# Transposes of x and of two weights by transposing DMAs, and a plain first group in a two-level matmul GLU kernel

**Profile.** How to read it: one execution, slowest core, us unless ns; L and a number is a source line. 1 busy time by engine, 2 the same in 40 slices (tenths; PEclk the granted TensorE clock), 3 DMA queues, 4 the chain that set the end, 5 groups by cost and what they waited for, 6 DMA issues and landing times.

```text
span 1547.1 us, 32209 instructions
## 1 busy us (share of the span) xinstructions
PE 1490.2 (96%) x12435; PEld 1235.4 (80%) x12466; DVE 1029.8 (67%) x1370; ACT 740.5 (48%) x1267; POOL 358.5 (23%) x477
## 2 busy tenths in 40 slices
PE   5778899999999999999999999999999999999997
PEld 3667787887878788787878888787888878788883
DVE  6678686665756666575757656576666657567566
ACT  4466563553535355353535535354553535454342
POOL 3464222212122221212222211222221122222000
PEclk9899999999999999999999999999999999999999
DMA  6244653635345363544446353543636454453523
GB/s 218 98 153 159 230 207 103 201 134 171 137 151 172 106 207 125 172 140 154 163 115 208 117 175 146 151 157 120 201 118 182 149 147 152 129 191 110 183 104 82
DMA packets 53369, 237.35 MB, mean 153 GB/s; under 512 B 6560, under 2 KB 7136, under 8 KB 35808
## 3 DMA queue, kind: packets, MB, share of 16 engines
q1 hardware_dynamic: 53216, 235.20, 46.6%
HBM read 207.91 MB, written 27.26 MB: 152 GB/s over the span
## 4 chain that ended last, share of the span: by engine, by line
PE 87%; issue 5%; POOL 5%; DVE 1%; ACT 1%; DMA 1%; DVEq 0%; SPq 0%; POOLq 0%; ACTq 0%
PE banks L1115 71%; PE banks L1248 13%; PE banks L1081 3%; POOL stage L431 1%; POOL tmpw L438 1%; POOL stage L442 1%; POOL tmpw L448 1%; POOL tmpw L445 1%; POOL hT L470 1%; DMA stage<-in_L_cond_down_w_dram 1%; PE banks L1306 0%; ACT xin L525 0%; DVE h L823 0%; DMA h<-in_cond_dram 0%; DVE wmax L766 0%
## 5 line engine op out<-in xcount | busy, mean ns | idle before, releaser
L1115 PE MATMUL banks<-hT,wwin 128*128 128x256 f16 x7680 | 876.4, 273 | 7.1 <-ACT tcd L590 4.1
L1115 PEld LDWEIGHTS banks<-hT,wwin 128*128 128x128 f16 x7680 | 751.9, 98 | 96.5 <-issue 6.4
L1115 PE MATMUL banks<-hT,wres 128*128 128x256 f16 x3072 | 364.4, 276 | 2.7 <-POOL hT L470 2.2
L1115 PEld LDWEIGHTS banks<-hT,wres 128*128 128x128 f16 x3072 | 303.2, 99 | 44.2 <-issue 5.1
L805 DVE TENSOR_TENSOR tcd<-banks,tcd 128x512 f32<-128x512 f32 x128 | 88.5, 691 | 203.1 <-PE banks L1115 202.8
L1248 PE MATMUL banks<-tern,q 128*128 128x512 bf16 x930 | 210.5, 379 | 1.6
L456 POOL TENSOR_TENSOR s3b<-a 128x256 f32<-128x256 f32 x30 | 23.7, 789 | 795.6 <-DVE a L792 795.6
L833 DVE TENSOR_TENSOR runmax<-tcd,runmax 128x1024 f32<-128x1024 f32 x112 | 141.7, 1265 | 93.7 <-ACT tcd L585 93.7
L1248 PEld LDWEIGHTS banks<-tern,q 128*128 128x128 bf16 x960 | 94.0, 98 | 103.3
L559 ACT COPY ta<-banks 128x512 f32<-128x512 f32 x128 | 74.8, 584 | 212.4 <-PE banks L1115 212.4
L602 ACT ACTIVATE tcd<-banks,unscale 128x512 f32<-128x512 f32 x128 | 87.9, 687 | 167.3 <-PE banks L1115 167.3
(11 more groups left out here) (112 smaller groups left out, 975.8 us busy)
## 6 DMA issues: line engine op xcount, KB each, us to landing
wwin<-ws_scratch SPq DMA_DIRECT2D x120, 1280.0 KB, 5.7
xres<-in_x_dram SPq DMA_DIRECT2D x68, 256.0 KB, 6.6
out_dram<-xres SPq DMA_DIRECT2D x128, 128.0 KB, 2.3
xin<-in_x_dram SPq DMA_DIRECT2D x60, 256.0 KB, 6.5
ws_scratch<-wwin SPq DMA_DIRECT2D x8, 1280.0 KB, 5.4
stage<-in_L_cond_up_w_dram SPq DMA_DIRECT2D x16, 512.0 KB, 4.7
q<-in_L_cond_down_w_dram SPq DMA_DIRECT2D x4, 1024.0 KB, 9.8
stage<-in_L_cond_down_w_dram SPq DMA_DIRECT2D x4, 1024.0 KB, 9.0
```

The source lines that it names most:

```text
L1115: last = pe.matmul(ps[:, jj * TH:(jj + 1) * TH], wtile(u, b, w_part, jj, k), hT[:, par, b, a_part, k, :], start=fresh and first, stop=jj = ...
```

**Starting point.**

| what | before |
|---|---|
| median of three runs | 1549.07 us |
| profiled execution | 1548.88 us, span 1547.1 us |
| TensorE busy (matmul) | 1490.2 us, 96% |
| VectorE, ScalarE, GpSimd busy | 1029.8, 740.5, 358.5 us |
| DMA moved | 237.35 MB, mean 153 GB/s |
| chain that ended last | TensorE 87%, issue 5%, GpSimd 5%, DMA 1% |

**Reference program.**

```python
def act_quant(x):
    scale = 127.0 / jnp.clip(jnp.max(jnp.abs(x), axis=-1, keepdims=True), 1e-05, None)
    return jnp.clip(jnp.round(x * scale), -128.0, 127.0) / scale
def weight_quant(w):
    scale = 1.0 / jnp.clip(jnp.mean(jnp.abs(w)), 1e-05, None)
    return jnp.clip(jnp.round(w * scale), -1.0, 1.0) / scale
scale = cond @ norm_w.T + 1.0                      # (64, 512)
ms = jnp.mean(x * x, axis=-1, keepdims=True)
h = x * (scale[:, None, :] * jax.lax.rsqrt(ms + EPS))
val, gate = jnp.split(h @ up_w.T, 2, axis=-1)      # up_w (4096, 512)
h = val * jax.nn.gelu(gate, approximate=False)
y = act_quant(h) @ weight_quant(down_w).T          # down_w (512, 2048)
return y + x
```

**Patch.** The normalised and scaled x of the later groups, the rows of the up weight (all blocks of units 1 to 7, the four combined ones of unit 0) and the ternary down weight are no longer transposed on TensorE. They are split into fp16 halves in row order in SBUF, and transposing DMAs, all issued from SyncE's queue, write the transposed halves. x gets its batch scale in row order, from a small DRAM scratch. ScalarE now scales the gate rows too. The first group multiplies the four plain weight blocks with 512-column matmuls into four PSUM banks a unit, instead of the seven products; the combined blocks are still made and stored for the later groups. The other groups' products stay, and the counters of their units begin at group 1.

```diff
+
+A11, A12, A22, S3, S1, S2, S4 = range(7)
+A21 = S1
+V1, V2, T2, T3, T1, T4, G2, G1 = range(8)
+
+RAW_ORDER = (G1, G2, V1, V2)
+T_ORDER = (T3, T1, T2, T4)
...
+            def turn_first(g, p, par):
+                e = xpair(g, p)
+                if isinstance(g, int) and g == 2:
+                    sp.wait_ge(value0_ready, 2 * NU)
+                if not isinstance(g, int) or g > 2:
+                    sp.wait_ge(p3_ready, NU * g - 2 * NU)
+                sp.wait_ge(lo_ready, 4 * e + 2)
+                src = xs[:, 0:3, :, :].rearrange("p k a n -> p (k a n)")
+                sp.dma_start_transpose(turned_x(par, p, 0, 3), src).then_inc(a_turned, 16)
+
+            def turn_sums(g, p, par):
+                e = xpair(g, p)
+                sp.wait_ge(lo_ready, 4 * e + 4)
+                src = xs[:, :, :, :].rearrange("p k a n -> p (k a n)")
+                sp.dma_start_transpose(turned_x(par, p, 3, 7), src).then_inc(s_turned, 16)
...
+            def turn_block(c, b, j):
+
+                if c > 1 and b not in (V1, V2):
+                    sp.wait_ge(value0_ready, 2 * c - 2)
+                    if b != G1:
+                        sp.wait_ge(ws_stored[c % 2], 16 * (c // 2))
+                dst = wblock(c, b).rearrange("p (k n) -> p k n", n=P)
+                sp.dma_start_transpose(dst, ring(j)).then_inc(raw_turned[j % RING], 16)
+
+            def turn_raw(c):
+                for i, b in enumerate(RAW_ORDER):
+                    sp.wait_ge(wlo_ready, raw_low(c, i))
+                    turn_block(c, b, raw_at(c, i))
+
+            def turn_t(c):
+                for i, b in enumerate(T_ORDER):
+                    if b == T4:
+                        sp.wait_ge(t4lo_ready, c + 1)
+                    else:
+                        sp.wait_ge(wlo_ready, t_low(c, i))
+                    turn_block(c, b, t_at(c, i))
...
+            def wait_turned(j):
+                sp.wait_ge(raw_turned[j % RING], 16 * (j // RING + 1))
 
...
             for c in range(NU):
-                    sp.wait_ge(asum_ready, c - 3)
+                if c == 1:
+                    store_weights(0)
                 if c + 1 < NU:
+                    turn_raw(c + 1)
+                if c == 0:
+                    turn_t(0)
+                else:
+                    store_weights(c)
+                if c + 2 < NU:
+                    sp.wait_ge(t4lo_ready, c + 1)
...
+                if 3 <= u < 7:
+                    t = u - 3
+                    sp.wait_ge(vb_ready, t + 1)
+                    if t < 2:
+                        sp.dma_start(raw[:, t, :], downw_t[t + 2]).then_inc(raw_loaded[t], 16)
+                    sp.wait_ge(vmin_ready, t + 1)
+                    dst = tern[:, :].rearrange("p (k d) -> p k d", k=NF)[:, :, t * P:(t + 1) * P]
+                    sp.dma_start_transpose(dst, vb).then_inc(down_turned, 16)
+                if u == 4:
...
+            def high_rows(g, p):
+
+                e = xpair(g, p)
+                act.wait_ge(a_ready, 2 * e + 2)
+                if not isinstance(g, int) or g > 1 or p > 0:
+                    act.wait_ge(s_turned, 16 * e)
+                act.copy(xs[:, 0:2, 0, :], xin[:, 0, :].rearrange("p (k n) -> p k n", k=2)).then_inc(hi_ready, 1)
+                act.copy(xs[:, 2, 0, :], xin[:, 1, TH:D]).then_inc(hi_ready, 1)
+
+            def high_sums(g, p):
+                e = xpair(g, p)
+                act.wait_ge(a_turned, 16 * e + 16)
+                for i in range(2):
+                    act.wait_ge(s_ready, 4 * e + 2 + 2 * i)
+                    act.copy(xs[:, 2 * i:2 * i + 2, 0, :], ssum[:, 2 * i:2 * i + 2, :]).then_inc(hi_ready, 1)
...
+            def block_high(c, b, j):
+                if j >= RING:
+                    act.wait_ge(raw_turned[j % RING], 16 * (j // RING))
+                act.copy(two(ring_half(j, 0)), wsource(c, b)).then_inc(whi_ready, 1)
+
+            def raw_high(c):
+                act.wait_ge(wgate_scaled, c + 1)
+                act.wait_ge(wval_scaled, c + 1)
+                for i, b in enumerate(RAW_ORDER):
+                    block_high(c, b, raw_at(c, i))
+
+            def t_high(c, i):
+                act.wait_ge(t_made, 4 * c + i + 1)
+                block_high(c, T_ORDER[i], t_at(c, i))
...
+            def block_low(c, b, j):
+                dve.wait_ge(whi_ready, j + 1)
+                dve.tensor_tensor(two(ring_half(j, 1)), wsource(c, b), two(ring_half(j, 0)),
                                   ALU.subtract).then_inc(wlo_ready, 1)
...
+            def glu0(c, j):
+                dve.wait_ge(gelu0_ready, 2 * c + j + 1)
+                at = (2 * c + j) * NT
+                dve.scalar_tensor_tensor(out=h[:, at:at + NT], in0=banks[:, 4 * (c % 2) + j, :],
+                                         scalar=unscale[:, c, 0:1], in1=ta[:, j, :], op0=ALU.mult,
...
             def scale_tile(g, p, half):
-                m = g * TG + 2 * p + half
-                dve.wait_ge(xT_ready, m + 1)
-                if half == 0 and (not isinstance(g, int) or g > 1 or p > 0):
-                    dve.wait_ge(lo_ready, 14 * g + 7 * p)
-                dst = a2 if half else a1
-                dve.tensor_tensor(dst[:, :, :].rearrange("p k (b t) -> p k b t", b=2),
-                                  xT_ps.rearrange("p (k b t) -> p k b t", k=KD, b=2),
-                                  batch_scale(g * TG + 2 * p), ALU.mult).then_inc(hs_ready, 1)
+
+                if half == 0:
+                    dve.wait_ge(rstd_ready, g * TG + 2 * p + 2)
+                    dve.wait_ge(sc_loaded[p], 32 * g)
+                w = xin[:, half, :]
+                dve.scalar_tensor_tensor(out=w, in0=w, scalar=rstd[:, 2 * p + half:2 * p + half + 1],
+                                         in1=sc[:, p, :], op0=ALU.mult, op1=ALU.mult).then_inc(a_ready, 1)
...
-            def turn_x(g, p, half):
-                m = g * TG + 2 * p + half
-                pe.wait_ge(xn_ready, m + 1)
-                pe.wait_ge(hs_ready, m)
-                for k in range(KD):
-                    last = turn(xT_ps[:, k * P:(k + 1) * P], xin[:, half, k * P:(k + 1) * P], ident[:, :])
-                last.then_inc(xT_ready, 1)
...
+            def plain_tile(c, j, half, wa, wb):
+
+                ps = banks[:, 4 * (c % 2) + 2 * half + j, :]
+                for b, ops in ((wa, slice(A11, A21 + 1, A21)), (wb, slice(A12, A22 + 1))):
                     for k in range(2):
+            def plain_unit(c):
+                for j in range(2):
+                    if j == 0:
+                        if c == 0:
+                            pe.wait_ge(wlo0_ready, 4)
+                        else:
+                            wait_turned(raw_at(c, 0))
+                            wait_turned(raw_at(c, 1))
+                    plain_tile(c, j, 1, G1, G2).then_inc(gate0_ready, 1)
+                    if c > 1:
+                        pe.wait_ge(h0_ready, 2 * c - 4 + j + 1)
+                    if j == 0 and c > 0:
+                        wait_turned(raw_at(c, 2))
+                        wait_turned(raw_at(c, 3))
+                    plain_tile(c, j, 0, V1, V2).then_inc(value0_ready, 1)
...
-            def turn_down(t):
...
+            pe.wait_ge(lo0_ready, KD)
+            for c in range(NU):
+                if c == 1:
+                    pe.wait_ge(wlo0_ready, 4)
+                plain_unit(c)
+            pe.wait_ge(h0_ready, 2 * NU - 2)
             for u in range(NU):
-                unit(0, u, 0, True, preparing=True)
-            for u in range(NU):
-                unit(1, u, 1, True, special=True)
+                unit(1, u, 1, special=True)
```

More of the change, by code:

```diff
@@ L155, in bass_bitlinear_glu_kernel @@
         xin_loaded = sem("xin_loaded")
+        scale_stored = sem("scale_stored")
+        sc_loaded = [sem("sc_loaded0"), sem("sc_loaded1")]
+        raw_turned = [sem(f"raw_turned{i}") for i in range(RING)]
+        a_turned = sem("a_turned")
+        s_turned = sem("s_turned")
+        down_turned = sem("down_turned")
         xres_loaded = [sem("xres_loaded0"), sem("xres_loaded1")]
@@ L253, in wslot, with ring, ring_half, raw_at @@
             return wwin[:, s * STREAM * BLK:(s + 1) * STREAM * BLK]
-        def operand(par, k, part, p):
-            return hT[:, par, k, part, :, p * P:(p + 1) * P]
+        def ring(j):
+            return early[:, (j % RING) * BLK:(j % RING + 1) * BLK]
+        def ring_half(j, part):
+            return ring(j)[:, part * 512:(part + 1) * 512]
+        def raw_at(c, i):
+            return i if c == 1 else 12 + 8 * (c - 2) + i
+        def t_at(c, i):
+            return 4 + 4 * c + i if c < 2 else 16 + 8 * (c - 2) + i
+        def raw_low(c, i):
+            return i + 1 if c == 1 else 10 + 7 * (c - 2) + i + 1
+        def t_low(c, i):
+            return 4 + 3 * c + i + 1 if c < 2 else 14 + 7 * (c - 2) + i + 1
+        def xpair(g, p):
+            return 2 * g - 2 + p
+        def turned_x(par, p, first, last):
```

(219 more changed lines are left out.)

573 lines of the change are left out of this document (215 added, 358 removed).

**Forecast.** TensorE was taken to bound the groups after the first, preparation the first group. 1549 - 24.6 (later groups) - 3 (second group) - 3 (first group) = about 1518 us, range 1490 to 1590.

**Outcome.** Run time went up by 3.0%.

| | changed kernel |
|---|---|
| median of four runs | 1597.38 us (1590.89 to 1599.4) |
| ratio to the kernel before | 1.0303 (95% interval 1.0283 to 1.0323), 3% slower |
| profiled execution | 1597.17 us, span 1595.4 us |

The page of the changed kernel: span, TensorE's row, then TensorE's granted clock and the DMA share over 40 slices of the span.

What follows compares the result with a forecast made beforehand.

Steps and rivals of the forecast that it cites:

- 3 us gained in the first group: First group, bound by preparation: plain matmuls and transposing DMAs gain 0 to 15 us, 3 as the likeliest.
- 3 in the second: Second group: the transposes of the down weight leave TensorE, about 3 us as an estimate.
- 24.6 in the later ones: Later groups: four transposes of x hold TensorE's chain 0.44 us, four quads a group, about 14 groups: 24.6 us go.
- 15 to 17 us: First group: expected time of one unit, against rounds of 17.5 us before.
- 4.4 MB a unit by 358 GB/s: First group: a unit's DMA traffic at the full rate implied by 172 GB/s at share 0.48, 12.3 us.
- if a transposing DMA moves like a copy: First group: the condition on the 12.3 us of DMA time a unit; no row before has a transposing DMA.
- the quarter of a copy's rate: First group: transposing DMAs might run at a quarter of a copy's rate, so a unit needs 30 us.
- The prediction's way to slower: First group: quarter-rate transposing DMAs cost 100 us more in all, kernel about 1621 us; chance of slower 0.32.
- The hand-over: From first into second group: a late hand-over, with latency from casts to landing, eats part of the 0 to 15 us.

**Why the prediction was wrong.**

**The main cause.** The kernel took 1597.4 us instead of 1518. All that left TensorE joined SyncE's single queue, and what the queue issued late, and what its transposing DMAs moved slowly, held TensorE up: the down product that follows the second group came 52.3 us late. Of these the first group lost 22.5 us, the hand-over into the second 14.4 and the second group 15.4; after it the kernel gained 4.0. The prediction had 3 us gained in the first group, 3 in the second and 24.6 in the later ones, and nothing lost.

The first group is the largest of the three losses. The prediction put a unit of it at 15 to 17 us, against 17.5 before, and the stage at 0 to 15 us gained. A unit took 23.2 us ((179.11 - 63.03) / 5, from the starts of units 2 and 7). Two things, each enough to hold a unit back, caused this. SyncE's single queue issued a unit's weight load only after the transposes of the rows loaded before, so load, row maxima, scaling, casts and transposes became one serial loop, of 24.7 us in the turn that starts at 85.6 us. And the transposing DMAs drained the ring of six blocks, into which ScalarE casts, too slowly. Issuing the loads one step earlier gave 10.4 us, and replacing the weights' transposes by copies of the same bytes, which leaves the blocks untransposed, gave 7.9. Both together gave 33.1 us: a unit then took 17.1 us, and the first group ended at 159.84 us, 9.1 us before that of the kernel before (168.97). Alone, each fix left the other limit: with the loads early, VectorE's wait for them fell from 27.3 to 0.7 us, and ScalarE's wait for undrained blocks rose from 2 to 38; with the copies alone VectorE still waited 22.0 us for the loads.

**The step that failed: bandwidth taken for the stage's limit.** The prediction divided 4.4 MB a unit by 358 GB/s and got 12.3 us, "if a transposing DMA moves like a copy". That is a floor for a queue that always has work. In the changed kernel the DMA engines moved nothing between 101 and 105 us, in the middle of a unit's loop, while rows were cast. What had to be asked was what must have happened before SyncE reaches the next load. With the loads early and copies in place of the transposes, which is the premise of that sum, a unit took 17.1 us and the first group gained 9.1: the forecast then holds, or nearly, up to the hand-over.

**The rate was off as well, but by less than the quarter of a copy's rate that the prediction feared.** Over the same 140 us of the first group, 50 to 190 us, the DMA share was 0.90 at 223 GB/s with transposes and 0.69 at 234 GB/s with copies. At the copies' rate (0.69 x 140 us for 234 GB/s x 140 us, 2.95 us a MB) the changed kernel's 31.2 MB would take 92 us of the engines' time instead of 126. About 46 transposes of 256 KB lie in that stretch, 12.1 MB, 36 us as copies, so some 70 as transposes: about twice, an estimate from these rows. The Trainium skill, "Advanced Engine Details and Errata", X-Bar Transpose (TRN2), says that transposing DMAs are as fast as regular ones; this trace does not agree, and the measurement decides. A transpose also held SyncE for 1.23 us at its issue and a copy for 0.47; that the engines were what was short is argued from their share, 1.02 with the loads issued early, and no run separates the two.

The prediction's way to slower, quarter rate and 30 us a unit for 1621 us, had the right place and sign and too strong a cause; it had no place for the queue's order.

**The hand-over.** The prediction let it eat a part of 0 to 15 us. TensorE stood 16.6 us before the second group for the transposed x. Its source was ready at 188.6 us, and the DMA was issued at 201.1, behind a load, four weight transposes and a scratch store. Issued ahead of those, on top of the earlier loads, it gave 10.7 us: the wait went, though 4.6 us more for the sum of the down weight and 6.0 for the sums of x came.

**The second group.** The prediction took 3 us off it for the down weight's transposes. It took 15.4 us more. TensorE waited 17.3 us in it instead of 2.2: 6.7 for the sum of the down weight, and 9.6 for streamed weights that SyncE issued behind the down weight's transposes and x. Its products after the stops ran at a granted clock of 0.50, twelve of them in 2.72 us instead of 1.47. That the streamed weights' place in the queue was the cause is read from the rows; no run moved them there.

**The later groups: right mechanism, wrong size.** The prediction took 24.6 us out of TensorE's queue, 0.44 us for each of four transposes in 14 groups. A whole group did fall from 89.80 to 88.05 us at its best, 1.75 of the 1.76 counted; the last group of the kernel before, which prepares no x, also shows 88.04. But only 4.0 us arrived at the end. In the 13 groups behind it that prepare x, 22.8 us were to be had. TensorE waited 8.2 us for streamed weights, which stood in SyncE's queue behind a transpose and the load of x: moving those one unit later took this wait away, and 7.2 us off the time. TensorE lost 7.4 us at its own loop's jump back: with the loop written out this went to zero, the waits for weights rose by 5, and the median was 5.4 us lower with overlapping runs. These two are 15.6 of the missing 18.8 us. Another 1.7 went after one of the waits, where 60 products took 8.39 us at a granted clock that began at 0.57, instead of 6.72; the rest was not found.

**What stays open.** With both main limits gone the kernel was still 0.96% slower than before (1564.3 us). Its first group ended 9.1 us earlier than before, so what is left lies behind it: a hand-over of 17.4 us instead of 2.2, and a second group of 97.8 us instead of 83.1. That the two weight fixes, the hand-over and the later groups add up was not tried in one kernel.

**What to carry to other kernels.**

Work moved from a compute engine to DMA joins a queue that runs in program order: write down for each load what stands ahead of it in that queue, and count the loop that closes through it, not only bytes per second. When two limits lie side by side, taking either away shows little (10.4 and 7.9 us here), and only both together show what they cost (33.1). Data that the next stage starts with needs its place in the queue ahead of data that it uses later: here TensorE stood 16.6 us for x, whose DMA was issued 12.5 us after its source was ready. A saving on the bounding engine reaches the end only as far as the transfers that feed it stay on time: here 4.0 of 22.8 us.

**What the hardware showed.**

- A transposing DMA of 256 KB inside SBUF held SyncE for 1.23 us or more at its issue, a copy of the same bytes for 0.47 or more. Those into the resident blocks landed after 3.3 us (median) as transposes and after 2.3 as copies.
- VectorE's subtraction that makes the low halves took 0.68 us before, from PSUM. With its source moved to SBUF it took 1.25 us on average in the first group, and 0.68 us where GpSimd was idle (at 88.97 us). In the changed kernel, the group between 50 and 190 us and the single one:

```profile
L903 DVE TENSOR_TENSOR tern<-stage,tern 128x512 f16<-128x512 f32 x30 | 36.1, 1251 | 0.0
...
88.97 0.68 DVE L903 TENSOR_TENSOR tern<-tmpw,tern 128x512 f16<-128x512 f32 x1
```

  The Trainium skill, "SBUF — State Buffer", Who interferes with whom, says that a VectorE instruction with two SBUF inputs contends with a GpSimd instruction that reads SBUF; the trace agrees. At (1.25 - 0.68) x 4 it adds 2.3 us to each unit's loop of load, casts and transposes in the first group.
- TensorE's jump back at the end of a loop over two groups cost 0.9 to 1.9 us in the changed kernel, and nothing with the loop written out; the kernel before shows 0.3 us once. Why it shows only now was not tried.
